# Layer 0 experts over 43 routed tiles instead of 44, with the odd last tile behind the loops

### Which function is being tuned?

```python
xf = x.reshape(-1, C)                                  # layer-normed tokens
logits = xf @ router_w.T                               # 8 experts
top_vals, top_idx = jax.lax.top_k(logits, 2)
top_w = jax.nn.softmax(top_vals, axis=-1)
comb = jnp.sum(jax.nn.one_hot(top_idx, 8) * top_w[..., None], axis=1)
out = jnp.zeros_like(xf)
for e in range(8):
    h = jax.nn.silu(xf @ w_gate[e]) * (xf @ w_up[e])   # 256 -> 512
    out = out + comb[:, e:e + 1] * (h @ w_down[e])     # 512 -> 256
out = out + jax.nn.silu(xf @ sg) * (xf @ su) @ sd
```

### Which lines change?

`RTILES` becomes 43. Each expert can leave one tile partly filled, and 4608 is a multiple of 128, so the eight experts never need more than 36 + 7 tiles. With 18 shared tiles the total is 61, an odd number: the loops, which take two tiles a turn, end one turn earlier, and the odd last tile (number 60) is written out behind them on each engine that has such a loop. `LAST` is now the pair index of that last tile. The masks and index columns that are built per routed tile have 43 columns instead of 44.

```diff
--- before.py
+++ after.py
@@ -85,11 +85,11 @@
 FC0, FC1 = F0 // P, F1 // P
 STILES = B * HW // P
 MAXT = B * HW // P
-RTILES = TOPK[0] * B * HW // P + NE
+RTILES = TOPK[0] * B * HW // P + NE - 1
 CAP = -(-3 * B * HW // (2 * NE))
 CT = 108
 CTILES = CAP // CT
-assert CTILES * CT == CAP and RTILES % 2 == 0 and STILES % 2 == 0 and B * HW % P == 0
+assert CTILES * CT == CAP and RTILES % 2 == 1 and STILES % 2 == 0 and B * HW % P == 0
 ROUND = 1.5 * 2.0 ** 23
 JUNK, SPARE = P, NE * CAP
 assert R * DM == P and NS * DG == P and CPB * TC >= LSEQ and NG * DG == DI and NM * NS == DS and TC <= BANK
@@ -1167,7 +1167,7 @@
         sg_ready, h_ready, down_done, eo_ready = sem("sg_ready"), sem("h_ready"), sem("down_done"), sem("eo_ready")
         block = ctx.enter_context(nc.Block())
         TILES, LOOSE = STILES + RTILES, 10
-        HALF, LAST = STILES // 2, (STILES + RTILES) // 2 - 1
+        HALF, LAST = STILES // 2, (STILES + RTILES) // 2
 
         def tile(i, off):
 
@@ -1208,10 +1208,12 @@
                     load_weights(tile(HALF, off), which)
             for off in range(2):
                 store(tile(HALF - 1, off))
-            with sp.Fori(HALF, LAST) as i:
+            with sp.Fori(HALF, LAST - 1) as i:
                 for off in range(2):
                     for which in range(2):
                         load_weights(tile(i, off + 2), which)
+            for which in range(2):
+                load_weights(tile(LAST, 0), which)
 
         @block.gpsimd
         def _(pool):
@@ -1258,7 +1260,7 @@
                 pool.indirect_dma_start(out=g["to"][r % 2][:, :], out_offset=bass.IndirectOffsetOnAxis(ap=row[:, r:r + 1], axis=0),
                                         in_=eo[:, r % 2, :], in_offset=None, compute_op=ALU.add).then_inc(added[r % 2], 16)
             for par in range(2):
-                pool.wait_ge(added[par], 16 * (RTILES // 2))
+                pool.wait_ge(added[par], 16 * ((RTILES + 1 - par) // 2))
 
         @block.tensor
         def _(pe):
@@ -1381,13 +1383,15 @@
             widen_routed(tile(HALF, 0), lambda: turn_routed(tile(HALF, 1)))
             narrow(tile(HALF, -1), shared=True)
             pe.wait_ge(w["down_loaded"], 16 * NE)
-            with pe.Fori(HALF, LAST) as i:
+            with pe.Fori(HALF, LAST - 1) as i:
                 for off in (1, 2):
                     widen_routed(tile(i, off), lambda: turn_routed(tile(i, off + 1)))
                     narrow(tile(i, off - 1))
-            widen_routed(tile(LAST, 1), lambda: None)
+            widen_routed(tile(LAST - 1, 1), lambda: turn_routed(tile(LAST, 0)))
+            narrow(tile(LAST - 1, 0))
+            widen_routed(tile(LAST, 0), lambda: None)
+            narrow(tile(LAST - 1, 1))
             narrow(tile(LAST, 0))
-            narrow(tile(LAST, 1))
 
         @block.scalar
         def _(act):
@@ -1460,11 +1464,14 @@
                     scale_out(tile(i, off - 1))
 
             two_tiles(HALF)
-            with act.Fori(HALF + 1, LAST) as i:
+            with act.Fori(HALF + 1, LAST - 1) as i:
                 two_tiles(i)
-            silu(tile(LAST, 1))
-            for off in (0, 1):
-                scale_out(tile(LAST, off))
+            silu(tile(LAST - 1, 1))
+            copy_routed(tile(LAST, 0))
+            scale_out(tile(LAST - 1, 0))
+            silu(tile(LAST, 0))
+            for off in (1, 2):
+                scale_out(tile(LAST - 1, off))
 
         @block.vector
         def _(dve):
@@ -1579,9 +1586,10 @@
             dve.sem_inc(rows_ready, 1)
             for n in range(9, LOOSE):
                 multiply(tile(0, n))
-            with dve.Fori(LOOSE // 2, TILES // 2) as i:
+            with dve.Fori(LOOSE // 2, LAST) as i:
                 for off in range(2):
                     multiply(tile(i, off))
+            multiply(tile(LAST, 0))
 
 
 def weights1(nc, a, g, ctx):
```

### Where does the old version spend its time?

The page is one execution under the profiler, slowest core; times in us unless marked ns, Lnnn a source line. Parts: engine busy times, 40 slices in busy tenths (PEclk is TensorE's granted clock), DMA queues, the critical chain, the costliest instruction groups (busy, mean ns, idle before and its releaser), DMA issues. The chain is left out here.

```text
span 1861.4 us, 22687 instructions
## 1 busy us (share of the span) xinstructions
PE 1570.8 (84%) x6468; PEld 980.9 (53%) x6469; DVE 1218.4 (65%) x2004; ACT 986.6 (53%) x1616; POOL 1158.1 (62%) x1136
## 2 busy tenths in 40 slices
PE   5788888888878999999982589888888868599996
PEld 3333333333348998888981234333333328466664
DVE  5899999999996621111115499999999997411112
ACT  4888888888641212222223788888888751112212
POOL 2699999999971002444445399999999982222310
PEclk8899999999998999999995699999999998599997
DMA  4898988888815116777755889888888834324313
GB/s 112 193 209 194 196 192 191 191 187 192 184 40 179 37 51 200 225 221 215 230 158 131 182 194 194 192 194 187 192 191 187 186 82 140 102 71 125 126 64 111
DMA packets 103395, 300.13 MB, mean 161 GB/s; under 512 B 18700, under 2 KB 74140, under 8 KB 92700
## 3 DMA queue, kind: packets, MB, share of 16 engines
q1 hardware_dynamic: 90760, 280.47, 62.1%
q0 software_dynamic: 12544, 18.63, 4.3%
HBM read 248.41 MB, written 49.19 MB: 160 GB/s over the span
## 5 line engine op out<-in xcount | busy, mean ns | idle before, releaser
L740 POOL TENSOR_TENSOR mamba_dbu<-mamba_rep 128x462 f32<-128x462 f32 x640 | 680.5, 1088 | 51.4 <-DMA mamba_rep<-bc_rows 25.2
L858 DVE TENSOR_TENSOR_SCAN mamba_state<-mamba_state,mamba_carry,mamba_dbu 128x462 f32<-128x462 f32 x440 | 500.4, 1169 | 17.6 <-POOL mamba_dbu L740 11.4
L540 PE MATMUL mamba_ysum<-mamba_hc,all_sel 128*128 128x462 f32 x880 | 399.3, 566 | 107.9 <-DVE mamba_hc L844 107.9
L663 ACT ACTIVATE mamba_state<-mamba_rep,all_m_acol 128x462 f32<-128x462 f32 x640 | 391.2, 639 | 177.7 <-DVE mamba_hc L844 122.9
L540 PEld LDWEIGHTS mamba_ysum<-mamba_hc,all_sel 128*128 128x128 f32 x880 | 161.1, 191 | 316.5 <-DVE mamba_hc L844 184.8
L844 DVE TENSOR_TENSOR mamba_hc<-mamba_state,mamba_rep 128x924 f32<-128x924 f32 (+1 forms) x240 | 247.0, 1029 | 0.0
L855 DVE TENSOR_TENSOR_SCAN mamba_last<-mamba_state,mamba_last,mamba_dbu 128x462 f32<-128x462 f32 x200 | 230.3, 1152 | 0.0
L1488 DVE TENSOR_TENSOR moe_h<-moe_sg,moe_up 128x512 f32<-128x512 f32 x62 | 42.6, 687 | 284.6 <-PE moe_up L1297 277.9
L735 POOL TENSOR_TENSOR mamba_hcp<-mamba_last,mamba_rep 128x462 f32<-128x462 f32 x200 | 214.5, 1073 | 4.8 <-DVE mamba_last L855 3.9
L535 PE MATMUL mamba_ysum<-mamba_hcp,all_sel 128*128 128x462 f32 x400 | 189.3, 555 | 0.0
L1258 POOL DMA_INDIRECT token_rows<-moe_eo,moe_row x44 | 69.8, 1586 | 134.8 <-ACT moe_eo L1431 123.9
(11 more groups left out here) (243 smaller groups left out, 2334.6 us busy)
## 6 DMA issues: line engine op xcount, KB each, us to landing
mamba_rep<-bc_rows SPq DMA_DIRECT2D x160, 462.0 KB, 14.0
mamba_rep<-dt_rows SPq DMA_DIRECT2D x160, 462.0 KB, 7.7
weights_wgu<-in_L_gu_dram SPq DMA_DIRECT2D x88, 512.0 KB, 4.4
dt_rows<-mamba_dd SPq DMA_DIRECT2D x160, 115.5 KB, 2.3
weights_w<-in_L_w_dram SPq DMA_DIRECT2D x16, 1024.0 KB, 8.2
mamba_xs<-seq_scratch SPq DMA_DIRECT2D x68, 116.0 KB, 9.7
normed_rows<-xn SPq DMA_DIRECT2D x16, 288.0 KB, 6.3
weights_wd<-in_L_wd_dram SPq DMA_DIRECT2D x8, 512.0 KB, 9.1
```

Source lines behind the costliest of these rows:

```text
L540: nc.tensor.matmul(ysum[:, 0:TC], sel[:, i % NG, :], hc[:, hc_slot(k, n), :], start=False, stop=end).then_inc(hc_summed, 1)
L663: nc.scalar.activation(state[:, state_bank(k, i), 0:TC], rep[:, par * REP_ROWS + i % NG, :], ACT.Exp, scale=m["acol"][:, i:i + 1]).then_in ...
L740: pool.tensor_tensor(dbu[:, i % 4, :], rep[:, first + NG + i % NG, :], rep[:, first + 2 * NG + i // NG, :], ALU.mult).then_inc(dbu_ready, 1)
L858: nc.vector.tensor_tensor_scan(bank, bank, dbu[:, i % 4, :], carry[:, i:i + 1], ALU.mult, ALU.add).then_inc(scan_done, 1)
```

### How long did it take before?

| what | value |
|---|---|
| median of 3 runs | 1864.92 us (1864.27 to 1867.18) |
| profiled execution, span on its core | 1861.4 us |
| PE busy (matmuls) | 1570.8 us, 84% |
| PE weight loads busy | 980.9 us, 53% |
| VectorE busy | 1218.4 us, 65% |
| ScalarE busy | 986.6 us, 53% |
| GpSimd busy | 1158.1 us, 62% |
| routed products of layer 0: scaled outputs | 44, of 473 ns each |
| DMA | 300.13 MB, mean 161 GB/s |

### Faster or slower?

New time over old: 0.9954, so close to no change.

| | before | after |
|---|---|---|
| median | 1865.86 us (1864.27 to 1867.18, 4 runs) | 1857.39 us (1855.88 to 1862.18, 4 runs) |
| span of the profiled execution | 1861.4 us | 1855.8 us (its own time 1857.48 us) |

The ratio after to before is 0.9954, with a 95% interval of 0.9939 to 0.997: 5.6 to 11.4 us less, 8.5 us by the medians. The forecast was 1859.1 us.

What follows compares the result with a forecast made beforehand. TensorE was taken to bound layer 0's routed stage, so one tile less saves its full 5.87 us, smaller terms zero: 1864.92 - 5.87 = 1859.05 us. Expected 1859.1 us, between 1856.3 and 1861.8 us.

Steps and rivals of the forecast that it cites:

- The form of the stage's end: End of layer 0's routed stage: same order as before, with the 0.91 us wait, all one period earlier.
- The second layer: Its chain follows the barrier after layer 0's last scatter and should be shifted unchanged.
- The strongest rival: Longer straight-line code behind the loops on TensorE and ScalarE: instruction wait of some 6 us, leaving about 1865 us; no chance given.
- Narrower masks: Masks of 43 instead of 44 columns on VectorE, earlier, under TensorE's shared tiles: put at zero.
- the tile's step: Layer 0's routed stage: 44 scaled outputs from 722.0 to 974.3 us, 252.3/43 = 5.87 us a tile, taken as the gain.
- TensorE sets the pace: Layer 0's routed stage, 880 to 930 us: TensorE busy 48.88 of 50 us, DMA engines at 0.77, weights in time.
- nothing of a tile is hidden: The removed tile's products, transposes, 1 MB of weights, gather and scatter all lie on the path: full 5.87 us gained.

### Why was the prediction right, and which of its terms was mis-sized?

**The cause.** The kernel got faster because one step of the routed tiles is gone from a stage in which one tile follows another, and the next layer starts 9 to 10 us behind the last scatter. The number that shows it: with 40 tiles in place of 44, and nothing else changed, the kernel took 1840.8 us against 1865.45 us, 6.16 us a tile; the change with its one tile measured 8.5 us less at first (interval 5.6 to 11.4 us) and 7.5 us less when timed again (4.5 to 10.4 us).

**What held.** The forecast was 5.87 us less, 1859.1 us, and the kernel took 1857.39 us, inside the range of 1856.3 to 1861.8 us. The form of the stage's end stayed as forecast: gate products directly behind the down products, and a wait of 0.86 us (before 0.91 us) ahead of the last down group. The second layer shifted with it: from its first issue to the end of the span 876.8 us before (1861.4 - 984.6) and 876.0 us after (1855.8 - 979.8). The strongest rival, a wait of some 6 us for instructions of the longer code behind the loops, didn't come: with all 44 tiles and the last turn of each loop written out the kernel took 1865.3 us against 1865.45 us. Narrower masks were put at zero, and with 43 tiles but masks and buffers for 44 the kernel took 1857.97 us, the same as the changed kernel beside it (the spread of 6 to 8 us would hide 1 or 2 us).

**What was mis-sized: the tile's step.** The prediction divided 252.3 us by 43 and took 5.87 us for the steady pace. That mean holds the two ends of the stage: a last step of 2.90 us and the one before of 5.26 us, where no other tile's products stand in between, and a first step of 7.16 us. Between the second output and the third last, where tiles follow one another, the step is longer:

| kernel | second output | third last | steps | one step |
|---|---|---|---|---|
| before, 44 tiles | 729.20 us | 966.12 us | 40 | 5.92 us |
| after, 43 tiles | 727.55 us | 961.62 us | 39 | 6.00 us |
| 40 tiles | 727.36 us | 944.09 us | 36 | 6.02 us |
| 44 tiles, gathers a tile earlier | 732.26 us | 953.02 us | 40 | 5.52 us |

A tile taken out of the middle is worth 5.9 to 6.0 us, not 5.87 us. The error is small, but four tiles at 6.0 us give 24.0 us, nearer to the measured 24.65 us than four at 5.87 us (23.5 us), though the interval of that measurement (21.5 to 28.4 us) holds both.

**What was incomplete in the argument: that TensorE sets the pace.** The prediction also said that nothing of a tile is hidden, and this held: a tile taken out gave its whole step. But not all of a step is TensorE's work. Its own work on a tile is 5.52 us. The rest, 0.4 to 0.5 us a tile on average, is a wait for gathered rows in every second tile or so, since GpSimd issues a gather behind the scatter of an earlier tile. In the trace before the weight loads of the transposes waited 15.0 us for them over 19 waits, nearly all of the 16.2 us by which the 40 steps in the middle (236.92 us) exceed the 220.76 us that the same 40 steps take with no such wait (in the kernel with earlier gathers, below). The prediction read a stretch of 50 us in which TensorE was busy 48.88 us as saturation; the other three 50 us stretches from 730 us on show 47.74, 47.00 and 46.87 us. With every gather issued one tile earlier and 44 tiles kept, TensorE is busy 50.00 of 50 us and loads weights for 48.09 us (46.28 us before), every step in the middle is 5.52 us, and the kernel takes 1848.38 us against 1865.83 us, 17.5 us less. That is more than twice what the tile gave. By the Trainium skill, page "Perfetto Trace Analysis", section "Identifying the Most-Contended Engine", matmul busy time says little about headroom and the busy share of the weight loads says more. This case agrees in direction: the weight loads' share rose from 46.28/50 = 93% to 48.09/50 = 96% when the pace rose, while matmul busy time had looked nearly full already.

The wait arises because a gather takes long to land and is issued shortly before it is needed: 5.0 us from issue at the median (3.8 to 6.0 us from 719 to 966 us, with the DMA engines at 0.76), while the transposes' turn can come 4.3 us after the issue (939.18 and 943.51 us). With the earlier gathers the median was 5.4 us and the lead 9.9 us (939.11 to 948.98 us), and no transpose waited for rows. By the Trainium skill, page "DMA: Bandwidth & Descriptors", section "Anatomy of one DMA — SWDGE (gpsimd) path", such a DMA costs some 2.0 us plus its bytes at 436 GB/s; an estimate from it for the 128 rows of 1 KB is 2.3 us. The measurement decides: beside the weight loads it is about twice that. Whether it is the weight loads that make it longer no run separates.

**What one pair of traces misled about.** The two spans differ by 5.6 us, near the forecast, but not for its reasons alone: the stage starts 1.6 us earlier, behind a Mamba block whose instructions are the same; the stage is 2.9 us shorter, one step of 5.92 us less and 39 steps that are each 0.08 us longer (3.1 us) by longer waits for gathers (18.1 us against 15.0 us); the rest, 1.1 us, comes behind it. Two traces with 44 tiles (before, and with the last turn of the loops written out) have stages of 252.3 and 254.0 us, three with 43 tiles have 249.4, 250.2 and 251.1 us.

**What stays open.** All 17 executions with 43 tiles (the change, the change again, and that with masks for 44) have a mean of 1858.3 us, 7.2 us below the mean of 1865.45 us of the 18 of before that ran beside two of these three. That is 1.2 us more than one step of 6.0 us. Masks, buffer addresses and the code behind the loops showed no gain of their own, and executions of one kernel spread over 6 to 8 us, so 1.2 us may be scatter; the runs don't decide it. Nor do they decide why four tiles were worth 26.5 us with the earlier gathers: the middle of the stage gives 22.1 us of it in the traces, and the entry into the stage, where the first expert weights land, gives most of the rest.

### What carries over to other kernels?

The price of a unit taken out of a pipeline is its steady step: measure it between units in the middle, since the first and last steps aren't like the others, and look at single steps. If they alternate (here between 5.5 us and mostly 6 to 7 us), something waits, and the order of issues behind that wait can be worth more than the unit. A gain of 0.3 to 0.5% can't be split into causes with one trace each, when the same program's executions spread as far; change the size by four units and time it.

### What did the runs show of the hardware?

An indirect gather of 128 rows took 5.0 us from issue to landing at the median (3.8 to 6.0 us) while expert weights were loaded and the DMA engines were busy for 0.76 of their time. So with tiles every 5.52 us a gather issued 4.3 us ahead of its use was too late in about half of the tiles, and one issued 9.9 us ahead was in time. The DMA engines had room: at 0.82 of their time and 240 GB/s they fed TensorE without a gap.
